# Flamingo block on one core: three value products ahead of the first x transposes, and batch 0 in another order

**Trace summary.** One profiled execution on the slowest core, in us unless ns is written; L12 is line 12 of the kernel. 1 busy time (PEld: TensorE's weight loads), 2 busy tenths in 40 slices (PEclk: granted clock), 3 DMA queues, 4 the chain that ended last, 5 costly groups with the idle time before them and its releaser, 6 DMA issues.

```text
span 950.6 us, 14697 instructions
## 1 busy us (share of the span) xinstructions
PE 908.5 (96%) x4327; PEld 729.2 (77%) x4328; DVE 434.9 (46%) x805; ACT 384.4 (40%) x743; POOL 268.9 (28%) x332
## 2 busy tenths in 40 slices
PE   7988999999799999999999999999999999999994
PEld 7666777778678888888888888888888888888883
DVE  6758868577871221721721635422532172136111
ACT  5565757543342222622622625322622262235221
POOL 7226555564411112212212212211311221212211
PEclk9999999997699999999999999999999999999997
DMA  8120232108372112631631543611551263121121
GB/s 296 65 89 1 78 100 77 56 34 312 101 288 44 22 22 41 218 96 35 204 115 33 195 125 110 221 22 22 172 160 22 38 214 102 33 33 22 33 33 22
DMA packets 27843, 92.90 MB, mean 98 GB/s; under 512 B 5104, under 2 KB 5104, under 8 KB 21296
## 3 DMA queue, kind: packets, MB, share of 16 engines
q1 hardware_dynamic: 19008, 72.03, 20.4%
q0 software_dynamic: 8672, 20.62, 11.7%
q10 hardware_dynamic: 144, 0.02, 0.0%
HBM read 73.98 MB, written 18.68 MB: 97 GB/s over the span
## 4 chain that ended last, share of the span: by engine, by line
PE 81%; issue 5%; POOL 4%; DVE 4%; ACT 2%; DMA 1%; SPq 0%; DVEq 0%; POOLq 0%; ACTq 0%
PE bank L264 71%; PE bank L1637 3%; PE bank L1623 2%; POOL ex_lo L839 1%; PE bank L1436 1%; POOL o_lo L819 1%; DMA xs<-in_x 1%; POOL xr L823 1%; PE bank L1430 1%; PE bank L1352 1%; PE bank L1372 1%; ACT hs L1024 1%; PE bank L1324 1%; PE bank L1332 0%; DVE tok_tile L710 0%
## 5 line engine op out<-in xcount | busy, mean ns | idle before, releaser
L264 PE MATMUL bank<-g_hi,gt_hi 128*128 128x512 f32 x592 | 236.6, 400 | 0.9 <-DVE gt_lo L736 0.9
L264 PE MATMUL bank<-g_hi,gt_lo 128*128 128x512 f32 x592 | 233.6, 395 | 0.0
L264 PE MATMUL bank<-g_lo,gt_hi 128*128 128x512 f32 x592 | 233.4, 394 | 0.0
L766 DVE TENSOR_TENSOR hid<-silu,bank 128x256 f32<-128x256 f32 x148 | 61.4, 419 | 307.1 <-ACT silu L1289 307.1
L1289 ACT ACTIVATE silu<-bank 128x256 f32<-128x256 f32 x148 | 56.6, 382 | 253.1 <-PE bank L264 253.1
L986 POOL COPY g_idx<-slot_idx 128x1 int32 x37 | 6.8, 184 | 470.0 <-ACT w_nxt L1303 470.0
L264 PEld LDWEIGHTS bank<-g_hi,gt_lo 128*128 128x128 f32 x592 | 110.9, 187 | 27.2
L264 PEld LDWEIGHTS bank<-g_hi,gt_hi 128*128 128x128 f32 x592 | 110.9, 187 | 26.6 <-issue 1.1
L264 PEld LDWEIGHTS bank<-g_lo,gt_hi 128*128 128x128 f32 x592 | 111.0, 187 | 25.6
L264 PE MATMUL bank<-dn_hi,hd_hi 128*128 128x512 f32 x296 | 126.0, 426 | 0.0
L264 PE MATMUL bank<-dn_hi,hd_lo 128*128 128x512 f32 x296 | 117.0, 395 | 0.0
(11 more groups left out here) (236 smaller groups left out, 1297.1 us busy)
## 6 DMA issues: line engine op xcount, KB each, us to landing
raw<-in_w_exp SPq DMA_DIRECT2D x48, 1024.0 KB, 5.5
xs<-in_x SPq DMA_DIRECT2D x4, 1024.0 KB, 7.1
out_rows<-xr SPq DMA_DIRECT2D x16, 256.0 KB, 2.1
h_rows<-dh SPq DMA_DIRECT2D x16, 256.0 KB, 2.1
xr<-in_x SPq DMA_DIRECT2D x3, 1024.0 KB, 5.5
raw<-in_w_attn SPq DMA_DIRECT2D x8, 256.0 KB, 6.0
raw<-in_w_attn SPq DMA_DIRECT2D x2, 1024.0 KB, 13.2
rows<-in_b_rows SPq DMA_DIRECT2D x1, 1024.0 KB, 13.6
```

The source lines that it names most:

```text
L264: mm = eng.matmul(psum, a(k), b(k), start=(first and k == 0 and j == 0), stop=(last and k == n - 1 and j == 2))
L766: dve.tensor_tensor(hid[:, p, :], silu[:, p, :], bank[p][:, 256:512], ALU.mult).then_inc(hid_done, 1)
```

**Old kernel.**

| what | before |
|---|---|
| median of three runs | 952.08 us |
| profiled execution: its own time, its span | 952.33 us, 950.6 us |
| TensorE matmuls busy | 908.5 us (96%) |
| VectorE busy | 434.9 us (46%) |
| ScalarE busy | 384.4 us (40%) |
| GpSimd busy | 268.9 us (28%) |
| share of TensorE in the chain that ended last | 81% |

**Reference program.**

```python
# x (4, 512, 512), context (4, 64, 512); layernorm, then cross attention with 16 heads of 32
q = layernorm(x) @ Wq.T + bq
k = context @ Wk.T + bk
v = context @ Wv.T + bv
scores = clip(q @ k.T / sqrt(32), -50, 50); masked columns are set to -50
ctx = softmax(scores) @ v
delta = residual_scale * (ctx @ Wo.T + bo)
x = x + tanh(g_xattn) * (layernorm(delta) * gamma + beta)
# then 8 experts of width 1024, the best two for each token
x = x + tanh(g_ffn) * sum_over_top2(w * (silu(h @ gate.T) * (h @ up.T)) @ down.T), h = layernorm(x)
```

**Modification.** A third value product (batch 1) is made before the x transposes of batch 0, into bank 3; those transposes go tile by tile, each after its own tile of `hs`, and the query products wait for `xt_lo` chunk by chunk. In batch 0 the statistics of batch 1, the copies `o_copy`, the exponentials 6 and 7, the split of the bias and the products with the values change places in the engines' lists.

```diff
--- before.py
+++ after.py
@@ -494,7 +494,7 @@
                 dve.tensor_tensor(bo_two[LO_ROW:LO_ROW + 1, :], rows[LO_ROW:LO_ROW + 1, 1, :],
                                   f32(bo_two[LO_ROW:LO_ROW + 1, :]), ALU.subtract).then_inc(bo_done, 1)
 
-            v_bank = {3: bank[5], 0: bank[4], 1: bank[0], 2: bank[1]}
+            v_bank = {3: bank[5], 0: bank[4], 1: bank[3], 2: bank[0]}
 
             def v_bias(i, places):
 
@@ -510,8 +510,8 @@
                 clip(b, 2)
                 clip(b, 3)
                 if not back:
+                    ln_statistics(b + 1)
                     q_low(b, 3)
-                    ln_statistics(b + 1)
                 elif front:
                     ln_statistics(b + 1)
                 if back:
@@ -519,7 +519,7 @@
                 clip(b, 4)
                 clip(b, 5)
                 if not back:
-                    v_bias(2, (2,))
+                    split_bias()
                     v_bias(3, (3,))
                 if back:
                     update_and_residual(b - 1, 1, 0)
@@ -529,8 +529,6 @@
                     x_low(b + 1, 1)
                 clip(b, 6)
                 clip(b, 7)
-                if not back:
-                    split_bias()
                 if front:
                     if not back:
                         x_low(b + 1, 0)
@@ -575,10 +573,11 @@
 
             dve.tensor_scalar(lim[:, :], mask_sb[:, :], 0.5, 2.0 * CLIP, ALU.is_gt, ALU.mult).then_inc(dset, 1)
             split_weight(2)
+            dve.wait_ge(row_load, 16)
+            v_bias(0, (NB, 0))
+            v_bias(2, (2,))
             for k in range(KC):
                 x_low(0, k, True)
-            dve.wait_ge(row_load, 16)
-            v_bias(0, (NB, 0))
             v_bias(1, (1,))
             k_low(0)
             q_low(0, 0)
@@ -1113,8 +1112,6 @@
                     q_high(b, 3)
                     o_copy(b, 0, back)
                 exps(4)
-                if not back:
-                    o_copy(b, 1, back)
                 exps(5)
                 if back:
                     o_copy(b, 1, back)
@@ -1123,10 +1120,12 @@
                 if back:
                     normalise_h(b - 1, 0)
                 else:
+                    o_copy(b, 1, back)
+                if front:
+                    x_high(b + 1, range(0, 2))
+                if not back:
                     exps(6)
                     exps(7)
-                if front:
-                    x_high(b + 1, range(0, 2))
                 if back:
                     normalise_h(b - 1, 1)
                 o_copy(b, 2, back)
@@ -1187,7 +1186,7 @@
             k_high(0)
             q_high(0, 0)
             q_high(0, 1)
-            act.wait_ge(kv_sb, 5)
+            act.wait_ge(kv_sb, 6)
             v_high(0)
             exp_and_high(0, 0, True)
             exp_and_high(0, 1, True)
@@ -1323,21 +1322,31 @@
                 for _ in range(n):
                     pe.transpose(psum[:, 0:P], ident[:, :], ident[:, :])
 
-            def x_transposes(n, chunks=range(KC), first=False):
+            def x_transposes(n, chunks=range(KC)):
                 pe.wait_ge(hs_done, n * TT + TT)
                 for k in chunks:
-                    if k >= 2 and not first:
+                    if k >= 2:
                         pe.wait_ge(xt_l, n * KC + k - 1)
                     for t in range(TT):
-                        tr = pe.transpose((k_bank[k] if first else bank[k % 2])[:, t * P:(t + 1) * P], hs[:, t, k * P:(k + 1) * P], ident[:, :])
+                        tr = pe.transpose(bank[k % 2][:, t * P:(t + 1) * P], hs[:, t, k * P:(k + 1) * P], ident[:, :])
                     tr.then_inc(xt_tr, 1)
 
+            def first_x_transposes():
+                for t in range(TT):
+                    pe.wait_ge(hs_done, t + 1)
+                    for k in range(KC):
+                        tr = pe.transpose(k_bank[k][:, t * P:(t + 1) * P], hs[:, t, k * P:(k + 1) * P], ident[:, :])
+                        if t == TT - 1:
+                            tr.then_inc(xt_tr, 1)
+
             def q_product(n, m):
-                if m == 0:
-                    pe.wait_ge(xt_l, n * KC + KC)
-                product3(pe, bank[2 + m % 2][:, :],
-                         lambda k: wq_hi[:, k, m * P:(m + 1) * P], lambda k: wq_lo[:, k, m * P:(m + 1) * P],
-                         lambda k: xt_hi[:, k, :], lambda k: xt_lo[:, k, :]).then_inc(q_mm, 1)
+                for k in range(KC):
+                    if m == 0:
+                        pe.wait_ge(xt_l, n * KC + k + 1)
+                    mm = product3(pe, bank[2 + m % 2][:, :], lambda _: wq_hi[:, k, m * P:(m + 1) * P],
+                                  lambda _: wq_lo[:, k, m * P:(m + 1) * P], lambda _: xt_hi[:, k, :],
+                                  lambda _: xt_lo[:, k, :], n=1, first=(k == 0), last=(k == KC - 1))
+                mm.then_inc(q_mm, 1)
 
             def scores(b, m):
 
@@ -1449,16 +1458,15 @@
 
             def first_half(b):
                 pv(b, 0, False)
+                pv(b, 1, False)
                 scores(b, 2)
-                v_product(1, bank[0])
-                pv(b, 1, False)
+                v_product(2, bank[0])
                 pv(b, 2, False)
+                pv(b, 3, False)
                 scores(b, 3)
-                v_product(2, bank[1])
-                pv(b, 3, False)
-                pv(b, 4, False)
                 pe.wait_ge(kv_sb, 2 + NB + 1)
                 x_transposes(b + 1, range(0, 2))
+                pv(b, 4, False)
                 pv(b, 5, False)
                 x_transposes(b + 1, range(2, KC))
 
@@ -1537,12 +1545,14 @@
             pe.wait_ge(setup, 22)
             v_product(3, bank[5], True)
             v_product(0, bank[4])
+            v_product(1, bank[3])
             pe.wait_ge(kv_sb, 2)
-            x_transposes(0, first=True)
+            first_x_transposes()
             pe.wait_ge(w_lo_done, 1)
             q_product(0, 0)
+            pe.wait_ge(kv_sb, 5)
             q_product(0, 1)
-            pe.wait_ge(kv_sb, 5)
+            pe.wait_ge(kv_sb, 6)
             scores(0, 0)
             pe.wait_ge(q_l, 1)
             q_product(0, 2)
```

**Outcome.** Faster: a run takes 1.1% less time than it did.

The changed kernel takes 942.5 us (median of 4 runs, 941.67 to 943.98) against 951.9 us for the kernel before (4 runs): the medians differ by 9.4 us, or 1.0%. The ratio on record is 0.9891, with a 95% interval of 0.9873 to 0.991, and says slightly more: 1.1%, about 10.4 us. The profiled execution took 943.98 us, its span is 942.2 us.

The account below looks back on a forecast made before the run. TensorE was taken to set the time nearly everywhere, with savings in the first 75 us reaching the end: 2.7 + 1.8 + 1.6 + 1.6 + 1.0 - 0.7 = 8.0 us off 952.1; predicted 944.0 us, range 941.0 to 948.0.

Parts of the forecast that it names:

- the moved value product: Batch 1's value product, 12 matmuls, leaves the middle of batch 0 and fills the first wait for normalised x: about 2.7 us gained.
- the query product by chunk: First query product begins at the first chunk and ends about one chunk behind the last low half: 1.8 us gained.
- ScalarE's order: In batch 0, copy behind the next exponential; normalisation of batch 1 starts earlier, TensorE waits perhaps 1 us, not 2.6: 1.6 gained.
- The waits of 0.8 us for copies: TensorE's waits for copies in the first 75 us go: 1.6 us gained.
- The bias split and the exponentials: Exponentials 6 and 7 between transposed copies' halves, and bias split before the last value bias, take 0.7 us back.
- Fewer restarts of TensorE: In the changed first 75 us, TensorE restarts less often: another 1 us gained.

**Why the prediction was right, and which of its terms were not.**

The forecast was 944.0 us (941.0 to 948.0); measured were 942.5 us. TensorE had stood still twice for 2.6 us on normalised x and for 1.9 us on the low halves, and that these waits are where the time goes was right. The split between the two halves of the change was not. The forecast gave 4.5 of its 8.0 us to the prologue (2.7 for the moved value product, 1.8 for the query product by chunk) and 3.5 us to the rest. With the prologue changed alone the kernel took 950.59 us, a ratio of 0.9976 or 2.3 us; the new order of batch 0 on all engines takes the ratio from there to 0.9891, 8.1 us more.

So the main cause of the gain is the new order of batch 0, on top of the new prologue. It lets the x of batch 1 be normalised 10.1 us earlier (45.51 against 55.64 us), and its transposes on TensorE start 9.5 us earlier (49.17 against 58.70 us), while the first query's high half is only 2.0 us earlier (28.26 against 30.24 us). Two parts, each undone alone in the changed kernel, cost the most (each figure is a difference of time ratios times 952 us, with 2 to 3 us of noise either way):

- The order of ScalarE's list in batch 0. With that order alone put back, the time ratio to the kernel before rose from 0.9891 to 0.9935, 4.2 us, and TensorE waited 3.9 us for the normalised x of batch 1. ScalarE had idled behind a copy whose input came late, with a ready exponential and the normalisation behind it. The Trainium skill, "TensorE: Matmul & The Clock Gate", section "Architectural detail: the array is 16× 32×32, not 1× 128×128", says that the queues of ScalarE and VectorE are strictly first in, first out; the trace agrees, with 2.70 us of idle time ahead of that copy and the next exponential right behind it, at 47.59 us; with the copy out of the way that exponential ran at 44.33 us.
- The query product that starts at the first chunk. With the wait for all four low halves put back, the ratio was 0.9938, 4.5 us more than the changed kernel. In the trace 1.8 us of it is the later start, and 1.4 us the clock: after 2.96 us of idle time six matmuls ran at 1.2 GHz (0.43 us from one to the next instead of 0.23). This is what the start by chunk saves in the new prologue; against the kernel before, the query product starts only 2.0 us earlier.

These two undone alone cost 8.7 us together. They are measured one at a time, so the sum isn't a strict split of the gain. The orders of TensorE and of VectorE in batch 0 were not put back by themselves.

Point by point:

- *The moved value product gains 2.7 us, since it fills an idle stretch of its own length.* Not borne out, and the largest term of the sum. With the product taken back into batch 0 and all else kept, the kernel took 943.66 us, ratio 0.9898 against 0.9891: 0.7 us, not clear of noise, and 0.3 us in the trace at the transposes of batch 1. Two things gave the rest back. Without it, the transposes run tile by tile as the tiles come, and the query product starts at 24.08 us instead of 25.24 us. And in batch 0 it stands in front of a 1.2 us wait for the last value bias that is there in any case. Work moved out of a stretch that ends in a wait only lengthens the wait. How little it brings also hangs on the order by tile: with the product early and the transposes by chunk the kernel took 941.74 us, 1.9 us less than with the product in batch 0 and by tile, so the move may be worth up to 1.9 us in the better order, still less than 2.7.
- *The chunked query product gains 1.8 us.* The start was 1.98 us earlier in the trace (25.24 against 27.22 us), so the overlap was sized well; undone in the changed kernel it costs 4.5 us, since the wait would there be 2.96 us long and drop the clock. In the kernel before, the low clock fell on the cheap transposes (3.60 us instead of 1.91) and not on the query product.
- *ScalarE's order lets the normalisation start about 2.5 us after the fourth exponential, TensorE comes to the transposes about 6 us earlier, and 1.6 us are gained.* The mechanism held: the normalisation started at 45.51 us, 2.4 us after that exponential at 43.13 us, and TensorE was ready for the transposes 8.1 us earlier (47.97 against 56.10 us), with 1.2 us of waiting left where about 1 was forecast. The term was too small, because it counted only the part of the 2.6 us wait that goes. In the old order of ScalarE this wait would now be 3.9 us, with the clock low behind it. And with the prologue changed and batch 0 in its old order, the fourth scores waited 2.0 us for clips behind the statistics, and the normalised x was still awaited for 2.6 us: VectorE's order has a share as well, since its statistics now run where it had idled for 2.47 us.
- *The waits of 0.8 us for copies go, 1.6 us.* They fell from 1.6 to 0.5 us. This goes with TensorE's order in batch 0 and not with ScalarE's: with the prologue changed alone they were still 1.6 us, and with ScalarE's list alone put back they were gone.
- *The bias split and the exponentials take 0.7 us back.* Seen: 1.2 us of waiting for the last value bias, behind the split, and 0.5 us for the copy behind exponentials 6 and 7. Together 1.7 us, which is the 0.7 us and the 1 us of waiting that the forecast left.
- *Fewer restarts of TensorE gain 1 us.* Not shown as a gain of its own; neither restart bears it out. Twelve matmuls of no use in the first idle stretch left the time unchanged (ratio 1.0001): the low clock moved from the transposes to the query product. In the same run the clock stayed up behind the second wait for normalised x, and the wait after it grew from 0.40 to 1.36 us. In the changed kernel a new stretch at a low clock stands at 70 to 78 us (0.79) and takes back 1.4 us of the 10.3 us gained by then. Why the clock falls there was not settled: the longest wait just ahead of it is 1.3 us, the kernel before has the same wait and keeps its clock, and so does the changed kernel with its first transposes by chunk (1.00).
- *The order by tile.* The forecast has no term for it. With the third value product ahead, all four tiles are ready when it ends, so by tile only delays the first chunk: by chunk the query product starts 0.92 us earlier and the kernel took 941.74 us (ratio 0.9879 against 0.9891, not clear of noise).

That the total came out close is in part luck: a term that was too large (2.7 us for about 0.7) and one that was not seen (1 us for restarts) stood beside two that were too small (1.8 for 4.5, and 1.6 for 4.2).

**What to carry to other kernels.**

Price work that is moved into an idle stretch by the wait that ends the stretch it leaves, not by its own length: if that stretch ends in a wait for another engine, most of the gain is lost. Read an engine off the critical path as a list in order, and look for an instruction that idles with ready work behind it: putting one late copy behind two ready pieces was worth about 4 us here. Start a product on its first ready chunk where the wait for the whole is some 3 us: here the later start would cost 1.8 us and the clock that falls in the wait another 1.4.

**What the runs showed of the hardware.**

- TensorE's granted clock fell to 1.2 GHz after idle stretches of different lengths, and not after all of them: at the end of the wait of 2.56 us ahead of the transposes (before), during the 2.96 us with the whole wait put back, and with the stretch filled, 0.6 us into the matmuls that followed an idle time of 1.99 us. A wait of 2.60 us for normalised x was followed by the low clock before the change; one of 2.59 us in the kernel with the first stretch filled was not. Waits of 1.2 us ahead of the first query product kept the clock at 2.4 GHz.
- Two VectorE copies of one row took longer beside a GpSimd subtraction. VectorE's timeline of the kernel after, 43 to 49 us:

```profile
44.85 1.40 DVE L490 TENSOR_SCALAR bo_two<-rows 1x512 fp32r<-1x512 f32 x1
46.27 1.40 DVE L491 TENSOR_SCALAR bo_two<-rows 1x512 fp32r<-1x512 f32 x1
```

GpSimd's timeline of the same kernel:

```profile
44.50 2.89 POOL L838 TENSOR_TENSOR ex_lo<-ex,ex_hi 128x512 fp32r<-128x512 f32 x2 [1.31 <-ACT ex_hi L1103]
```

In the kernel before the same two took 0.41 and 0.42 us, with GpSimd idle. With ScalarE's list put back, GpSimd has only one subtraction there, which ends between the two copies, and only the first copy is long:

```profile
44.81 1.39 DVE L490 TENSOR_SCALAR bo_two<-rows 1x512 fp32r<-1x512 f32 x1
46.23 0.42 DVE L491 TENSOR_SCALAR bo_two<-rows 1x512 fp32r<-1x512 f32 x1
```

GpSimd's timeline of that kernel:

```profile
44.47 1.45 POOL L838 TENSOR_TENSOR ex_lo<-ex,ex_hi 128x512 fp32r<-128x512 f32 x1 [1.32 <-ACT ex_hi L1103]
```

In the changed kernel the 2.0 us more lie right ahead of the value bias for which TensorE waits 1.2 us. The Trainium skill, "SBUF — State Buffer", section "Summary: rules for kernel authors", says that when VectorE is in its two-port mode, or has two inputs in SBUF while the GpSimd instruction reads SBUF, the second of the two to issue waits until the first has finished. The trace agrees: the long copy with ScalarE's list put back starts within the subtraction (44.81 us) and ends 0.3 us behind the subtraction's end (46.20 against 45.92 us), and the copy that starts after it takes 0.42 us. That such a copy, which has one input, runs in the two-port mode no row shows.
